# A four-layer graph network on 8 cores: another order of the input loads, and the engines' order lists written anew

**Trace summary.** The page is one execution under the profiler, slowest core; times in us unless marked ns, Lnnn a source line. Parts: engine busy times, 40 slices in busy tenths (PEclk is TensorE's granted clock), DMA queues, the critical chain, the costliest instruction groups (busy, mean ns, idle before and its releaser), DMA issues.

```text
span 103.5 us, 2262 instructions; the slowest of 8 cores (102.4 to 103.5 us)
## 1 busy us (share of the span) xinstructions
PE 97.0 (94%) x656; PEld 87.8 (85%) x656; DVE 83.1 (80%) x385; ACT 72.5 (70%) x181; POOL 69.7 (67%) x91
## 2 busy tenths in 40 slices
PE   6996799999999999999999999999999999999960
PEld 6974778767788999999999997998999999999920
DVE  0153398999889998999999999999989728878990
ACT  4034537488546858999985899999999999990000
POOL 4043273938997979599799611948694998779720
PEclk9999999999999999999999999999999999999998
DMA  2888999830000000000000000000000000000225
GB/s 35 289 226 238 322 341 186 274 160 24 0 0 3 0 3 0 10 0 0 0 0 6 0 0 0 0 0 3 6 0 3 0 0 0 6 0 13 89 101 203
DMA packets 3583, 6.57 MB, mean 64 GB/s; under 512 B 498, under 2 KB 1778, under 8 KB 3572
## 3 DMA queue, kind: packets, MB, share of 16 engines
q1 hardware_dynamic: 3572, 6.44, 20.5%
HBM read 5.39 MB, written 1.05 MB: 62 GB/s over the span
## 4 chain that ended last, share of the span: by engine, by line
PE 76%; DVE 9%; DMA 8%; issue 2%; SPq 2%; DVEq 0%
PE psum L855 68%; DMA raw<-in_wqk_dram 8%; PE psum L851 7%; DVE XA L662 1%; DVE H L657 1%; DVE XA L796 1%; DVE wrow L746 1%; PE psum L989 1%; DVE stats L596 1%; DVE hT L730 0%; DVE var L648 0%; DVE hT L645 0%; DVE m_lo L672 0%; SPq L257 0%; SPq L262 0%
## 5 line engine op out<-in xcount | busy, mean ns | idle before, releaser
L309 POOL TENSOR_TENSOR rstd<-var,minus_half 128x2 f32<-128x2 f32 x16 | 11.5, 723 | 12.4 <-DVE var L609 12.2
L628 DVE TENSOR_TENSOR hT_lo<-psum,hT_hi 128x512 fp32r<-128x512 f32 x16 | 10.8, 676 | 2.4 <-ACT hT_hi L580 2.3
L431 ACT ACTIVATE H<-XA,nmr 128x256 f32<-128x256 f32 x16 | 7.2, 500 | 6.9 <-DVE nmr L615 6.9
L441 ACT ACTIVATE hT_hi<-psum 128x512 fp32r<-128x512 f32 x12 | 7.2, 598 | 4.6 <-PE psum L851 4.6
L855 PE MATMUL psum<-pw_lo,hidden_hi 128*128 128x258 f32 x32 | 9.6, 300 | 0.1
L855 PE MATMUL psum<-hT_lo,pw_hi 128*128 128x256 f32 x32 | 9.5, 298 | 0.0
L855 PE MATMUL psum<-pw_hi,hidden_lo 128*128 128x258 f32 x32 | 9.1, 283 | 0.0
L855 PE MATMUL psum<-pw_hi,hidden_hi 128*128 128x258 f32 x32 | 9.0, 282 | 0.0
L855 PE MATMUL psum<-hT_hi,pw_lo 128*128 128x256 f32 x32 | 9.0, 280 | 0.0
L855 PE MATMUL psum<-hT_hi,pw_hi 128*128 128x256 f32 x32 | 8.9, 279 | 0.0
L855 PE MATMUL psum<-vy,eb 128*128 128x257 f32 x32 | 8.6, 390 | 0.1
(11 more groups left out here) (169 smaller groups left out, 364.0 us busy)
## 6 DMA issues: line engine op xcount, KB each, us to landing
raw<-in_w_dram SPq DMA_DIRECT2D x2, 512.0 KB, 11.7
out_dram<-XA SPq DMA_DIRECT2D x4, 256.0 KB, 2.1
XA<-in_x_dram SPq DMA_DIRECT2D x3, 256.0 KB, 8.4
raw<-in_wqk_dram SPq DMA_DIRECT2D x1, 513.0 KB, 7.8
raw<-in_wqk_dram SPq DMA_DIRECT2D x1, 512.0 KB, 3.8
adjT<-in_adjT_dram SPq DMA_DIRECT2D x4, 128.0 KB, 7.7
wv<-in_wv_dram SPq DMA_DIRECT2D x2, 256.0 KB, 7.8
adj<-in_adj_dram SPq DMA_DIRECT2D x1, 512.0 KB, 11.0
```

Source lines behind the costliest of these rows:

```text
L309: gp.tensor_tensor(rstd[g][:, :], var[g][:, :], minus_half[:, :], ALU.pow).then_inc(s_ln[g], 1)
L431: last = sc.activation(H[g][:, b, :], X[l][g][:, b, :], ACT.Relu, bias=nmr[g][:, b:b + 1])
L441: sc.activation(hT_hi[g][:, :, :, :], quarters(g, A), ACT.Copy).then_inc(s_hi[l], 1)
L628: v.tensor_tensor(hT_lo[g][:, :, :, :].rearrange("p c b n -> p (c b n)"), flat(g, A), hT_hi[g][:, :, :, :].bitcast(F32).rearrange("p c b n ...
```

**Old kernel.**

| | before |
|---|---|
| median of 3 runs | 107.39 us (106.25 to 110.54) |
| the profiled execution's own time | 105.61 us |
| its span on the slowest core | 103.5 us (cores 102.4 to 103.5) |
| PE (matmul) busy | 97.0 us, 94% of the span |
| PEld (weight load) busy | 87.8 us, 85% |
| DVE busy | 83.1 us, 80% |
| ACT busy | 72.5 us, 70% |
| POOL busy | 69.7 us, 67% |

**Task.**

```python
h = relu(layernorm(x)); x = x + L0(h)   # qk = h@Wqk; w = sum(q * (adj @ k)) / 16; softmax over the nodes of w, times h@Wv
h = relu(layernorm(x)); x = x + L1(h)   # attention: adj * exp(q k^T), rows normalised, times v (biases on q, k, v)
h = relu(layernorm(x)); x = x + L2(h)   # A = exp(leaky(8*tanh((s_i + s_j)/8))) * adj, normalised, times h@w
h = relu(layernorm(x)); x = x + L3(h)   # two hypergraph convolutions through a hidden width of 512, layernorm between
```

**Change tried.** The loads become a list in `ORDER`, too, and are issued in another order. The first half of pair 0's x goes first, then wqk0, the second half of x, wqk1, cols and the first adjacency; x.3 goes ahead of x.2; wv1, w2 and the two last weights go ahead of adj. The other four lists keep their steps and put them in another order in many places: so `m1` stands in front of `gather0.0` on TensorE, `bqk` behind `masked.0` on GpSimd, and `second_b.3` in front of `scatter_a.1` near TensorE's end. No step's own work is changed.

```diff
 ORDER = {
+    "sync": """
+        x_a wqk0 x_b wqk1 cols adjT.0 wv0 x.1 adjT.1 x.3 x.2 adjT.2 adjT.3 mask_rows rows wv1 w2 w32 w31 adj
+    """,
     "tensor": """
-        m0 turn0.0 gather0.0 vecs m1 project0_a.0 turn0.1 gather0.1 project0_b.0 project0_a.1 turn_w.0
-        project0_b.1 turn0.2 turn_soft.0 gather0.2 turn0.3 gather0.3 turn_w.1 project0_a.2 project0_b.2
...
-        turn_sq.1 first_1.3 second_a.2 turn_sq.2 scatter_a.0 scatter_b.0 second_b.2 second_a.3 turn_sq.3
-        scatter_a.1 second_b.3 scatter_b.1 scatter_b.2 scatter_a.2 scatter_a.3 scatter_b.3
+        m0 turn0.0 m1 gather0.0 vecs project0_a.0 turn0.1 gather0.1 project0_b.0 project0_a.1 turn_w.0 turn0.2
+        project0_b.1 gather0.2 turn_soft.0 turn0.3 gather0.3 turn_w.1 project0_b.2 project0_a.2 turn_soft.1
...
+        first_1.3 scatter_b.0 scatter_a.0 second_a.2 turn_sq.2 second_b.2 second_a.3 turn_sq.3 second_b.3
+        scatter_a.1 scatter_a.2 scatter_b.1 scatter_b.2 scatter_a.3 scatter_b.3
     """,
     "vector": """
-        stats0.0 aggr0.0 eps0.0 neg0.0 has.0 lo_m0 lo0.0 stats0.1 aggr0.1 eps0.1 has.1 neg0.1 stats0.2 binv.0
-        aggr0.2 eps0.2 binv.1 stats0.3 lo0.1 aggr0.3 eps0.3 neg0.2 w0_b.0 w0_a.0 lo_m1 neg0.3 wrow.0 w0_a.1
...
+        stats0.0 aggr0.0 neg0.0 eps0.0 has.0 lo0.0 lo_m0 stats0.1 aggr0.1 eps0.1 binv.0 neg0.1 has.1 stats0.3
+        out_vecs stats0.2 lo0.1 aggr0.2 neg0.2 aggr0.3 neg0.3 eps0.3 eps0.2 binv.1 w0_b.0 w0_a.0 w0_a.1 wrow.0
...
     "scalar": """
-        norm0.0 hi0.0 hi_m0 hi_wv0 gathered0.0 norm0.1 hi0.1 hi_m1 gathered0.1 norm0.2 exp0.0 hi_wv1 norm0.3
...
+        norm0.0 hi_m0 hi0.0 hi_wv0 gathered0.0 norm0.1 hi_m1 hi0.1 gathered0.1 norm0.2 exp0.0 hi0.2 norm0.3
...
     "gpsimd": """
-        bqk rstd0.0 masked.0 lo_wv0 rstd0.1 masked.1 rstd0.2 rstd0.3 scaled.0 scaled.1 masked.2 masked.3 xv.0
...
+        rstd0.0 masked.0 bqk lo_wv0 rstd0.1 masked.1 rstd0.2 rstd0.3 masked.2 scaled.0 masked.3 scaled.1
...
@@ block.sync
-            sp.dma_start(raw[0][:, :], wqk0_in).then_inc(s_wqk0, 16)
-            sp.dma_start(XA[0][:, 0, :], x[0][:, 0, :]).then_inc(s_x[0], 16)
-            sp.dma_start(XA[0][:, 1, :], x[0][:, 1, :]).then_inc(s_x0b, 16)
-            sp.dma_start(cols[:, :], cols_in).then_inc(s_cols, 16)
-            adjT_pair(0)
-            sp.dma_start(raw[1][:, :], wqk1_in).then_inc(s_wqk1, 16)
-            sp.dma_start(wv0[:, :, :], wv0_in).then_inc(s_wv0, 16)
-            x_pair(1)
-            adjT_pair(1)
-            x_pair(2)
-            adjT_pair(2)
-            sp.dma_start(mask_rows[:, :, :], mask_rows_in).then_inc(s_mrows, 16)
-            x_pair(3)
-            adjT_pair(3)
-            sp.dma_start(wv1[:, :, 0:D], wv1_in).then_inc(s_wv1, 16)
-            sp.dma_start(rows[:, :], rows_in.broadcast_to([P, rows_in.shape[1]])).then_inc(s_rows, 16)
-            sp.dma_start(w2[:, :, 0:D], w2_in).then_inc(s_w2, 16)
-            sp.dma_start(adj[:, :, :, :], adj_in).then_inc(s_adj, 16)
-            sp.dma_start(raw[3][:, :], w32_in.rearrange("p k d -> p (k d)")).then_inc(s_w32, 16)
-            sp.dma_start(raw[2][:, :], w31_in.rearrange("p c h -> p (c h)")).then_inc(s_w31, 16)
+            for step, g in program("sync"):
+                if step == "x" and g > 0:
+                    sp.dma_start(XA[g][:, :, :], x[g]).then_inc(s_x[g], 16)
+                if step == "x_a":
+                    sp.dma_start(XA[0][:, 0, :], x[0][:, 0, :]).then_inc(s_x[0], 16)
...
```

More of the change, by code:

```diff
@@ L22 @@
 ORDER = {
+    "sync": """
+        x_a wqk0 x_b wqk1 cols adjT.0 wv0 x.1 adjT.1 x.3 x.2 adjT.2 adjT.3 mask_rows rows wv1 w2 w32 w31 adj
+    """,
     "tensor": """
-        m0 turn0.0 gather0.0 vecs m1 project0_a.0 turn0.1 gather0.1 project0_b.0 project0_a.1 turn_w.0
-        project0_b.1 turn0.2 turn_soft.0 gather0.2 turn0.3 gather0.3 turn_w.1 project0_a.2 project0_b.2
-        turn_soft.1 project0_a.3 turn_w.2 turn1.0 gram.0 project0_b.3 gram.1 turn_soft.2 mix1.0 values1a.0
-        turn1.1 turn_w.3 scores1.0 values1b.0 values1a.1 mix1.1 turn_soft.3 average1.0 gram.2 turn1.2
@@ L28 @@
[L28 to L32, removed]
@@ L33 @@
-        turn_sq.1 first_1.3 second_a.2 turn_sq.2 scatter_a.0 scatter_b.0 second_b.2 second_a.3 turn_sq.3
-        scatter_a.1 second_b.3 scatter_b.1 scatter_b.2 scatter_a.2 scatter_a.3 scatter_b.3
+        m0 turn0.0 m1 gather0.0 vecs project0_a.0 turn0.1 gather0.1 project0_b.0 project0_a.1 turn_w.0 turn0.2
+        project0_b.1 gather0.2 turn_soft.0 turn0.3 gather0.3 turn_w.1 project0_b.2 project0_a.2 turn_soft.1
+        project0_a.3 turn_w.2 gram.0 turn1.0 gram.1 project0_b.3 turn_soft.2 mix1.0 values1a.0 turn1.1
@@ new lines @@
+        turn_w.3 scores1.0 values1b.0 mix1.1 turn_soft.3 values1a.1 average1.0 gram.2 values1b.1 turn1.2
+        scores1.1 bw2 mix1.2 average1.1 turn2.0 values1b.2 values1a.2 scores1.2 hidden2.0 turn1.3 turn_s.0
+        gram.3 average1.2 turn2.1 mix1.3 values1a.3 average2.0 scores1.3 values1b.3 turn_D.0 turn2.2 hidden2.1
+        average1.3 turn_s.1 hidden2.2 gather.0 turn_s.2 average2.1 turn2.3 first_0.0 first_1.0 turn_D.1
+        hidden2.3 average2.2 turn_s.3 second_b.0 gather.1 turn_D.2 second_a.0 average2.3 first_1.1 gather.2
@@ L35 @@
+        first_0.1 turn_sq.0 turn_D.3 first_1.2 first_0.2 gather.3 second_a.1 second_b.1 first_0.3 turn_sq.1
+        first_1.3 scatter_b.0 scatter_a.0 second_a.2 turn_sq.2 second_b.2 second_a.3 turn_sq.3 second_b.3
+        scatter_a.1 scatter_a.2 scatter_b.1 scatter_b.2 scatter_a.3 scatter_b.3
     """,
     "vector": """
-        stats0.0 aggr0.0 eps0.0 neg0.0 has.0 lo_m0 lo0.0 stats0.1 aggr0.1 eps0.1 has.1 neg0.1 stats0.2 binv.0
-        aggr0.2 eps0.2 binv.1 stats0.3 lo0.1 aggr0.3 eps0.3 neg0.2 w0_b.0 w0_a.0 lo_m1 neg0.3 wrow.0 w0_a.1
@@ L39 @@
[L39 to L48, removed]
@@ L49 @@
-        out_b.0 var_h_b.2 var_h_a.3 z_b.2 out_a.1 z_a.2 var_h_b.3 out_b.1 z_a.3 z_b.3 out_b.2 out_a.2 out_a.3
+        stats0.0 aggr0.0 neg0.0 eps0.0 has.0 lo0.0 lo_m0 stats0.1 aggr0.1 eps0.1 binv.0 neg0.1 has.1 stats0.3
+        out_vecs stats0.2 lo0.1 aggr0.2 neg0.2 aggr0.3 neg0.3 eps0.3 eps0.2 binv.1 w0_b.0 w0_a.0 w0_a.1 wrow.0
+        lo_m1 prow.0 lo0.2 wa soft.0 w0_b.1 x1.0 stats1.0 wrow.1 aggr1.0 eps1.0 lo0.3 prow.1 w0_b.2 w0_a.2
+        shift1.0 soft.1 x1.1 wrow.2 stats1.1 prow.2 aggr1.1 eps1.1 lo1.0 has.2 shift1.1 w0_a.3 has.3 soft.2
@@ new lines @@
+        x1.2 w0_b.3 stats1.2 wrow.3 binv.2 lo1.1 prow.3 aggr1.2 eps1.2 p1.0 soft.3 x1.3 shift1.2 stats1.3 x2.0
+        aggr1.3 eps1.3 stats2.0 lo1.2 binv.3 aggr2.0 neg2.0 p1.1 eps2.0 shift1.3 out_bw2 x2.1 deg.0 lo2.0
+        stats2.1 aggr2.1 neg2.1 p1.2 eps2.1 s2.0 asum lo1.3 leaky.0 x2.2 a2.0 stats2.2 aggr2.2 lo2.1 neg2.2
+        x3.0 stats3.0 eps2.2 aggr3.0 eps3.0 neg3.0 p1.3 scaleG.0 lo2.2 s2.1 x2.3 leaky.1 stats2.3 aggr2.3 s2.2
+        a2.1 neg2.3 deg.1 lo3.0 x3.1 leaky.2 stats3.1 eps2.3 aggr3.1 lo2.3 a2.2 neg3.1 eps3.1 lo_h_0.0
@@ L50 @@
+        scaleG.1 s2.3 lo_h_1.0 x3.2 leaky.3 deg.2 stats3.2 a2.3 aggr3.2 eps3.2 neg3.2 scaleG.2 lo3.1 deg.3
+        x3.3 stats3.3 aggr3.3 neg3.3 eps3.3 lo3.2 var_h_a.0 scaleG.3 var_h_b.0 lo_h_1.1 lo_h_0.1 z_a.0 lo3.3
+        z_b.0 lo_h_1.2 lo_h_0.2 var_h_b.1 var_h_a.1 z_b.1 lo_h_0.3 lo_h_1.3 var_h_a.2 out_a.0 var_h_b.2
+        out_b.0 z_a.1 z_b.2 var_h_a.3 z_a.2 var_h_b.3 out_a.1 z_a.3 out_b.1 z_b.3 out_a.2 out_b.2 out_a.3
         out_b.3
@@ L52 @@
     "scalar": """
-        norm0.0 hi0.0 hi_m0 hi_wv0 gathered0.0 norm0.1 hi0.1 hi_m1 gathered0.1 norm0.2 exp0.0 hi_wv1 norm0.3
[L54 to L61, removed]
+        norm0.0 hi_m0 hi0.0 hi_wv0 gathered0.0 norm0.1 hi_m1 hi0.1 gathered0.1 norm0.2 exp0.0 hi0.2 norm0.3
+        hi_wv1 gathered0.2 gathered0.3 hi0.3 exp0.1 norm1.0 hi_w2 exp0.2 gram_out.0 hi1.0 norm1.1 u1.0 hi1.1
@@ new lines @@
+        exp0.3 gram_out.1 exp1.0 v1.0 u1.1 norm1.2 hi_w31 hi1.2 gram_out.2 exp1.1 v1.1 norm2.0 u1.2 norm1.3
+        hi2.0 hi_w32 exp1.2 norm2.1 v1.2 hi1.3 tanh2.0 gram_out.3 exp2.0 y2.0 hi2.1 u1.3 norm2.2 exp1.3 v1.3
+        hi2.2 norm3.0 scaleR.0 tanh2.1 y2.1 exp2.1 scaleH.0 hi3.0 norm2.3 tanh2.2 y2.2 hi2.3 exp2.2 relu_0.0
+        hi_h_0.0 relu_1.0 hi_h_1.0 scaleR.1 norm3.1 tanh2.3 scaleH.1 square_0.0 exp2.3 y2.3 hi3.1 square_1.0
+        norm3.2 scaleR.2 scaleH.2 relu_1.1 hi3.2 norm3.3 hi_h_1.1 relu_0.1 hi_h_0.1 scaleR.3 hi_h_1.2
@@ L62 @@
+        square_1.1 hi3.3 square_0.1 relu_0.2 relu_1.2 hi_h_0.2 square_0.2 square_1.2 relu_0.3 square_0.3
+        hi_h_0.3 relu_1.3 hi_h_1.3 square_1.3 scaleH.3
     """,
     "gpsimd": """
-        bqk rstd0.0 masked.0 lo_wv0 rstd0.1 masked.1 rstd0.2 rstd0.3 scaled.0 scaled.1 masked.2 masked.3 xv.0
-        lo_wv1 rstd1.0 beta rstd1.1 full1.0 gamma rstd1.2 scaled.2 full1.1 xv.1 full1.2 rstd1.3 rstd2.0 lo_w2
-        scaled.3 lo_w31 rstd2.1 xv.2 full1.3 xv.3 lo_w32 rstd2.2 rstd3.0 rstd2.3 xb.0 xb.1 rstd3.1 xbh.0 xb.2
@@ L67 @@
-        rstd3.2 sqsum.0 rstd3.3 xbh.1 xbh.2 rstd_h_b.0 rstd_h_a.0 xb.3 sqsum.1 sqsum.2 rstd_h_b.1 rstd_h_a.1
```

(38 more changed lines are left out.)

**Forecast.** TensorE, nearly without idle time, was taken to bound the kernel. A start loss of 0.1 to 0.4 us against some tenths from small waits and perhaps 0.3 us at the end nearly cancel: 106.9 us, range 105.5 to 108.6 us.

**Outcome.** New time over old: 1.0445, so slower.

The changed kernel takes 110.81 us (median of 6 runs, 109.73 to 111.23) against 107.27 us of the kernel before in the same comparison. The ratio is 1.0445, with a 95% interval of 1.0324 to 1.0565: slower by 4.5%. Some executions of a kernel run some per cent slower as a whole, with cores at a lower clock, so each ratio here compares the fast executions alone and is not the quotient of the two medians (110.81 / 107.27 = 1.033). The profiled execution took 109.76 us, and its spans by core are 105.5 to 107.6 us, against 102.4 to 103.5 us before.

A forecast was written before the change was run, and what follows sets the result against it.

The forecast's parts named there:

- TensorE has no idle time from about 11 us on: TensorE, 20 to 40 us: 19.70 of 20 us busy, so only the start and the last 8.5 us can move.
- The rewritten end: Last 8.5 us, TensorE busy for 4.87 us: the last second product, one scatter earlier, gives perhaps 0.3 us.
- wqk1 lands 0.6 to 0.9 us earlier: Start: wqk1, issued two places earlier, some 0.9 us, lands at 10.0 to 10.3 us instead of 10.85 us.
- the gather comes behind m1: TensorE's start: the gather leaves the free wait for wqk1, so 1.0 us of it returns to the path.
- the first projection starts at 13.8 to 14.1 us: TensorE's start: wqk1's landing plus 3.8 us, against 13.66 us before, a loss of 0.1 to 0.4 us.
- The strongest way to the other side: Start: late adjacency and wv0 hold first projection until about 16 us; with worse end 110.0 us; slower by over 2%: 0.10.

**Why the prediction was wrong.**

The cause of the 4.5% is twofold. The larger part is the new order lists: the way from the first projection (the first products of the first layer) to TensorE's last product grows from 86.6 to 89.4 us on the slowest core, 2.8 us, and by about as much on every core and with either order of the loads. Some 1.9 us of this come from VectorE instructions that now stand beside long ones of GpSimd, which hold them, at a time when VectorE has no slack. The smaller part is the half of x that is loaded in front of wqk0: the slowest core starts its first projection 1.5 us later (15.13 instead of 13.66 us). Less some 0.2 us at the very end this is the 4.1 us by which the slowest span grew. Both were shown by taking them away: with only wqk0 loaded first again the kernel took 109.08 us instead of 110.81 (1.0279 instead of 1.0445 of the time before), and with that and two small VectorE steps rewritten in a form that is not held it took 106.91 us (1.0055), otherwise in the change's order.

**TensorE has no idle time from about 11 us on and no step is removed, so what can move is the start and the end.** This step failed, and it is the main one. That TensorE was full (20.00 us of 20 from 30 to 50 us) bounds what can be gained, not what can be lost. VectorE was busy for 18.59 us of that same stretch, so by estimate some 1.4 us more of it were enough to make it the engine that TensorE waits for. The profile of before had the signs: VectorE at 9.6 of 10 us from 40 to 50 us, and one instruction on 128x2 numbers (the step binv) at 0.69 us where its three sisters took 0.15 to 0.16 us. In the changed kernel two of them took 1.07 and 1.10 us, the multiplication wrow on 2x128 numbers took 0.74 and 0.55 us in place of 0.27 and 0.28, and one product eb of two SBUF operands 0.96 us in place of 0.42: about 2.6 us more of holding in that stretch. TensorE lost 1.8 us between 30 and 50 us.

Each small held instruction ends within 0.02 to 0.07 us of the GpSimd instruction beside it. The same work split in two 128x1 instructions took 0.2 us in the same place, and with GpSimd's instructions cut short, the unsplit one of pair 2 took 0.15 us. The Trainium skill, "SBUF — State Buffer", section "Who interferes with whom", says that GpSimd shares one pair of SBUF ports with VectorE, that whichever issues first keeps it for a whole instruction, that tensor_scalar can take the pair in a two-port mode unless it also writes out its accumulator, and that an instruction with two SBUF inputs contends with a GpSimd instruction that reads SBUF. The traces here agree: wrow in the accumulating form took 0.33 to 0.34 us at all four places, and eb was still held, 1.03 us.

**The rewritten end gives perhaps 0.3 us.** TensorE's wait of 0.39 us in front of its last four products is gone, but a wait of 0.38 us stands at 88.25 us, where there was none before. From TensorE's last product to the end of the span took 3.2 us before and 3.1 us after. So the end gave next to nothing.

**wqk1 lands 0.6 to 0.9 us earlier, the gather comes behind m1, and the first projection starts at 13.8 to 14.1 us.** The start was taken to hang on wqk1: its landing, then m1, the gather and the vectors. wqk1 landed earlier still, at 9.0 us instead of 10.85 us on the slowest core (issued at 2.12 us, 6.9 us to landing), and did not decide: m1 (the product from wqk1) started only at 11.34 us, behind m0 (the product from wqk0). That half of the cores started the first projection by 13.63 us and the other half from 14.22 us on, around the forecast, is in part luck. The term for wqk0 was missing. The sum began at wqk1 and took m0 for granted. But the change also issues wqk0 second: issued at 1.18 us, it let m0 start only at 7.39 us on the slowest core, and at 5.54 to 7.39 us over all cores, where before it was 4.72 to 6.00 us. m0 itself, the same eight products, took 2.00 us on a core that started it at 6.99 us and 3.39 us on the slowest. With wqk0 first again m0 started at 4.73 to 5.83 us; with the half x first, in a run of the changed kernel with two VectorE steps moved, one core's m0 started as late as 8.59 us. The slowest core decides, so a load that lands at uneven times costs its worst case.

**The strongest way to the other side: the adjacency and wv0 come late, 110.0 us.** The time came close, the mechanism did not: the adjacency was there at 9.72 us, in time for the new list. With the new loads under the old lists, where the kernel took 112.23 us, the gather did wait, 0.15 to 2.12 us; but on six of the eight cores what came last was not the adjacency but a small GpSimd step (bqk) that stands in front of its scaling and waits for cols.

**The clock was in no term.** The granted clock fell to 0.50 on two cores of the changed kernel after waits of 2.3 and 2.5 us for wqk0, and m0 took 3.34 and 3.39 us there. A third core, whose rows show a clock of 1.00 at that time, took 3.68 us for m0 and spans 107.4 us, the slowest 107.6 us; so the granted clock of the rows does not tell the slow m0 from the fast one, and why it took 3.3 to 3.8 us on four cores and 2.0 us on three is open. By the two cores that started m0 at 6.99 and 7.11 us (2.00 and 3.68 us long, first projection at 13.63 and 14.85 us) it is worth about 1.1 us by estimate, and it is inside the 1.5 us of the late start. With one half of the change alone a fall was much of the loss: at the lower level m1 took 3.68 us instead of 1.98 us. That is in the main why the halves do not add up: the new loads alone cost 5.5%, the new lists alone 5.2%, both together 4.5%.

What stays open: with the start mended and the small steps unheld, the way behind the first projection is 87.4 to 87.9 us, still about 1 us longer than before. Only some 0.3 us of that are idle time of TensorE (1.24 instead of 0.94 us), in which the held eb may have a part; no run took its holding away alone. The other 0.8 us are TensorE's busy time, 86.47 instead of 85.67 us for the same products in another order, and no run shows why. Why the half of x slows wqk0 was not taken apart either: on one core the trace shows 150 in place of 280 GB/s between 2.7 and 5.4 us at the same busy share of the DMA engines, no more.

**What to carry to other kernels.**

An engine at 93% beside one at 100% is not slack: before a reordering is called neutral, sum what it can add to the second engine, too. In the page of before, look for one instruction form whose copies differ in length (0.16 and 0.69 us) and end with an instruction of another engine: here it was held by that neighbour, and its length moved with the order. Make such steps immune (another form, one column at a time) before the order is tuned. Sum the start from the first load that TensorE needs, not only from the one it waited for before, and keep the first load of the longest chain first, as the slowest core pays for it.

**What the runs showed of the hardware that was not expected.**

- A VectorE instruction on 128x2 numbers took 0.15 to 1.23 us, by what GpSimd did beside it; as two 128x1 instructions it took 0.19 to 0.21 us at all four places.
- With two held steps moved, one of them took 0.15 us, but the other (1.23 us) and eb (1.20 us) were held for longer, and the time stayed where it was, 110.68 us.
- A load of 128 KB issued 0.4 us ahead of one of 512 KB, with the rest of the queue behind them, made the user of the large one start up to 1.6 us later on the worst core than with the large one first (7.39 against 5.83 us).
- Cores of one execution differed in whether the granted clock fell at the start. It fell after single waits of 2.0 to 2.8 us and on two cores after several shorter ones, and stayed at 1.00 in the rows of a core that waited 3.39 us. On a core that fell m1 took 3.69 us, on one that did not 1.98 us.
- m0, eight products alike, took 2.0 us on some cores and 3.3 to 3.8 us on others, also where the rows show a granted clock of 1.00.
